# First attention of a Flamingo block on one core: score and value products alternate chunk by chunk

## The edit

The value products of slot s-1, which stood behind all score products of slot s, now stand between them: value chunk c-2 ahead of score chunk c, with the last two value chunks behind the spread sum. The transposition of the maximum now comes after two of the three key projections of the next slot, where it stood ahead of them; the first values projection stands between this transposition and the spreading of the maximum. The sums of squares come after all three values projections, where they stood ahead of the third. On ScalarE the last copy of the values and the square roots of the key norms (`deviations`) change places.

```diff
--- before.py
+++ after.py
@@ -386,6 +386,8 @@
             def scores(s):
                 b, g = divmod(s, NKV)
                 for c in range(KC):
+                    if s and c >= 2:
+                        weigh(s - 1, (c - 2,))
                     n = rows_of(c)
                     if c == 0:
                         pe.wait_ge(k_done, NP * (s + 1))
@@ -457,17 +459,18 @@
                 scores(s)
                 if s:
                     spread_sum(s - 1)
-                    weigh(s - 1, range(KC))
+                    weigh(s - 1, range(KC - 2, KC))
+                if s + 1 < NSLOT:
+                    project_keys(s + 1, (0, 1))
                 turn_max(s)
                 if s + 1 < NSLOT:
-                    project_keys(s + 1, (0, 1))
+                    project_values(s + 1, 0)
                 spread_max(s)
                 if s + 1 < NSLOT:
                     project_keys(s + 1, (2,))
-                    project_values(s + 1, 0)
                     project_values(s + 1, 1)
+                    project_values(s + 1, 2)
                     square_sums(s + 1)
-                    project_values(s + 1, 2)
                 if s and s % NKV == 0:
                     project_out(s // NKV - 1)
             spread_sum(NSLOT - 1)
@@ -692,8 +695,8 @@
                     if s + 1 < NSLOT and i < 2:
                         values(s + 1, i)
                 if s + 1 < NSLOT:
+                    values(s + 1, 2)
                     deviations(s + 1)
-                    values(s + 1, 2)
             copy_sum(NSLOT - 1)
```

## What the kernel has to compute

```python
q = (hidden @ Wq + bq)      # 16 heads of 128
k = (encoder @ Wk + bk)     # 4 heads of 128
v = (encoder @ Wv + bv)
k = jnp.repeat(k, 4, axis=1); v = jnp.repeat(v, 4, axis=1)
q = rmsnorm(q, qn_w); k = rmsnorm(k, kn_w)
scores = einsum('bhsd,bhed->bhse', q, k) * scale + mask
probs = softmax(scores)                     # over the 1444 context rows
out = einsum('bhse,bhed->bhsd', probs, v)
x = x + tanh(g_xattn[0]) * (out @ Wo)
```

## Where the time went without the edit

| | |
|---|---|
| median of the timed runs | 3238.64 us |
| profiled execution: time, span | 3236.07 us, 3234.4 us |
| TensorE matmul busy over the span | 2628.0 us (81%) |
| slots of the first attention: first and last transposition of a maximum (L422) | 138.1 us and 1244.3 us |
| from L422 to the next slot's, slot without a halved clock (637.13 to 670.84 us) | 33.7 us |
| the same, slot with one (601.83 to 637.13 us; mean granted clock 0.90) | 35.3 us |
| TensorE's longest waits, 100 to 1290 us: for GpSimd's sum (L417) | 30.8 us in 14 waits, the longest 17.2 us |

### Profiler output for the unedited kernel

The page is one execution under the profiler, slowest core; times in us unless marked ns, Lnnn a source line. Parts: engine busy times, 40 slices in busy tenths (PEclk is TensorE's granted clock), DMA queues, the critical chain, the costliest instruction groups (busy, mean ns, idle before and its releaser), DMA issues. The chain is left out here.

```text
span 3234.4 us, 49602 instructions
## 1 busy us (share of the span) xinstructions
PE 2628.0 (81%) x19521; PEld 1675.1 (52%) x19521; DVE 2404.3 (74%) x3292; ACT 1676.2 (52%) x1718; POOL 1496.6 (46%) x652
## 2 busy tenths in 40 slices
PE   6899999999999996697983767666776677667689
PEld 3566666666666563485761444444444444444456
DVE  5466666667565754317997999999999999999742
ACT  3333433343343332012335888878888888888720
POOL 0022322232222322002322888888888888888810
PEclk9899999999999998698996998999899989998889
DMA  3000000000000000235865987888788878887620
GB/s 132 1 19 2 19 2 19 2 19 20 2 19 2 1 2 12 104 105 138 201 152 131 165 167 143 154 155 156 140 149 158 158 138 154 157 161 135 118 69 11
DMA packets 783144, 290.30 MB, mean 90 GB/s; under 512 B 714688, under 2 KB 764480, under 8 KB 782528
## 3 DMA queue, kind: packets, MB, share of 16 engines
q1 hardware_dynamic: 782912, 287.14, 43.4%
HBM read 95.69 MB, written 20.58 MB: 36 GB/s over the span
## 5 line engine op out<-in xcount | busy, mean ns | idle before, releaser
L1625 DVE CUSTOM_DVE_ANT_0 a_sc<-a_banks,all_sq 128x1536 f32<-128x1536 f32 (+1 forms) x800 | 1284.8, 1654 | 30.6 <-PE a_banks L1674 27.0
L1562 POOL TENSOR_SCALAR a_pt<-a_pp 128x3072 bf16<-128x3072 uint8 x400 | 1091.0, 2751 | 248.2 <-DMA a_pp<-a_pi 236.3
L1575 ACT ACTIVATE a_pi<-a_sc,a_nb 128x2888 uint8<-128x2888 f32 x400 | 1076.0, 2691 | 248.7 <-DVE a_nb L1593 240.3
L1674 PE MATMUL a_banks<-a_kb,a_qb 128*128 128x512 f16 (+1 forms) x2304 | 632.3, 385 | 391.1 <-DVE a_mx L1625 343.6
L311 POOL TENSOR_TENSOR a_big<-a_big 128x2400 f32<-128x2400 f32 x32 | 168.5, 5266 | 915.4 <-ACT a_big L671 915.4
L1711 PEld LDWEIGHTS a_banks<-a_vb,a_pt 128*128 128x128 bf16 (+1 forms) x9216 | 367.0, 97 | 234.0 <-POOL a_pt L1562 64.7
L1674 PEld LDWEIGHTS a_banks<-a_kb,a_qb 128*128 128x128 f16 x2304 | 166.7, 99 | 570.5 <-DVE a_mx L1625 415.6
L1711 PE MATMUL a_banks<-a_vb,a_pt 128*128 128x16 bf16 (+1 forms) x9216 | 382.2, 171 | 42.9 <-POOL a_pt L1562 42.7
L396 PE MATMUL a_banks<-a_QT,a_KT 128*128 128x400 f32 (+1 forms) x768 | 281.6, 518 | 1.9
L410 PE MATMUL a_banks<-a_big,a_V 128*128 128x400 f32 (+1 forms) x768 | 271.0, 506 | 0.0
L533 DVE SCALAR_TENSOR_TENSOR a_big<-a_banks,a_krs,a_mt 128x400 f32<-128x400 f32 (+1 forms) x384 | 241.2, 633 | 38.2 <-PE a_banks L396 26.4
(11 more groups left out here) (243 smaller groups left out, 3044.7 us busy)
## 6 DMA issues: line engine op xcount, KB each, us to landing
a_cx<-in_ctxT SPq DMA_DIRECT2D x8, 1444.0 KB, 5.9
a_kb<-k_split SPq DMA_DIRECT2D x64, 180.5 KB, 3.7
a_kl<-k_split SPq DMA_DIRECT2D x16, 722.0 KB, 6.6
k_split<-kv_kT SPq DMA_DIRECT2D x44, 256.0 KB, 3.6
kv_ctx<-in_ctxT SPq DMA_DIRECT2D x20, 512.0 KB, 4.4
m_wi<-in_wi SPq DMA_DIRECT2D x8, 1024.0 KB, 8.4
m_wo<-in_wo SPq DMA_DIRECT2D x8, 1024.0 KB, 10.8
a_pp<-a_pi SPq DMA_TRANSPOSE x400, 3.7
```

The costliest lines, as they stand in the source:

```text
L1562: pool.tensor_scalar(pt[:, g], pp[:, g].bitcast(U8).rearrange("p b (q s) -> p b s q", s=2), 1.0, 0.0, ALU.mult, ALU.add).then_inc(conv_don ...
L1575: act.activation(pi[:, g, 0:RK], sc[:, (NR * t + g) % NPAIR, :], ACT.Exp, bias=nb[:, t % 2:t % 2 + 1], scale=1.0, accum_out=sums[:, j % 3, ...
L1625: dve.tensor_tensor_reduce(sc[:, (NR * t + g) % NPAIR, UAT[s]:UAT[s] + w], flat[:, s * 3 * BANK:s * 3 * BANK + w], sq[:, column[t]:column[ ...
L1674: mm = pe.matmul(psum[:, b, 0:w], qb[:, par, g, qt * P:(qt + 1) * P], kb[:, par, at:at + w], start=True, stop=True)
```

## On the chip

New time over old: 1.0096, so slower.

The changed kernel is slower. Its median is 3270.01 us (3266.63 to 3271.21, four runs) against 3237.37 us for the kernel before (3234.57 to 3244.03, four runs). The ratio is 1.0096, with a 95% interval from 1.0078 to 1.0114. That is about 32.6 us more.

A forecast was written before the change was run, and what follows sets the result against it. The prediction took TensorE to bound the slots: 26 us more in 24 plain slots and 27 us in seven with an output projection, sum 53 us, plus 0 to 25 us for the halved clock; 3298 us, range 3268 to 3330 us.

The forecast's parts named there:

- The slots with a projection: Seven slots: TensorE idles 4 us for the square roots, where it was 1.26 us; about 3.9 us more each, 27 us.
- the uncovered maximum tree: In slots with an output projection, the tree behind the last score no longer hides; part of the 3.9 us more per slot.
- The plain slots: Slots without an output projection: transposition starts at +31.7 instead of +29.2 us; each slot grows 1.1 us, 24 slots 26 us.
- the first evacuation: Behind the value copies, table load and square roots: moves from +11.7 to about +12.8 us, leaving TensorE about 1.7 us idle.
- The way from there to the next subtraction: Behind the transposition, a 1.9 us projection replaces 3.2 us of keys.
- TensorE's idle time in a slot before: In a 33.7 us slot at full clock, TensorE idles about 2 us.
- The halved clock: Costs 1.6 us in roughly twelve slots before; at least as often with idle time behind the thin squares, 0 to 25 us more.

## Looking back

### Why the prediction had the side and the largest term right and the total too high

**The outcome and its main cause.** The kernel became 32.6 us slower (3270.01 against 3237.37 us, ratio 1.0096, 1.0078 to 1.0114). The prediction was 3298 us, with a range from 3268 to 3330 us, so the measured time lies 2 us inside the lower end. The two profiled executions differ by 34.5 us, and 28.6 us of that lie in the seven slots with an output projection, which went from 41.14 to 45.23 us. The projection shares a PSUM bank with the sums of squares and must wait for ScalarE's square roots of them. Before, three values projections and the squares kept TensorE busy until 1.26 us ahead of the roots; now no values projection stands behind the squares (2.16 us less work there), the roots come 0.5 us later, and TensorE stood idle for 3.8 us. With the projection in a bank of its own the changed kernel took 3243.16 us, 0.13% above the kernel before (-0.02% to 0.28%), and these slots 41.24 us. The same bank in the kernel before changed it by -0.1% (-0.21% to 0.02%), so the bank alone is not what brought the 27 us.

**The slots with a projection: the wait right, the total in part by luck.** The prediction said that TensorE would idle for 4 us instead of 1.26 us, that the uncovered maximum tree would add 1.1 us, and that each of seven slots would take 3.9 us more, 27 us in all. The trace has 3.8 us of idle time and 4.09 us a slot, 28.6 us in all. The rest is put together otherwise than forecast. Waiting for the maximum costs 0.34 us, not 1.1 us. Three of the seven slots before had run at half clock for some 6 us (42.2 us, against 40.4 us for the four at full clock) and had no wait for the roots, so on average the wait had been 0.7 us. Over the seven slots TensorE's waits in the trace grew by 3.3 us a slot, and TensorE's busy time by 0.8 us, which the prediction had not put into this term. Against the four slots at full clock the slots grew by 4.9 us. With the wait taken away, 3.5 of the 4.0 us that a slot gave back were the wait.

**The plain slots: mechanism right, size too large.** The prediction said 1.1 us more in each of 24 slots, 26 us, since the last score would come later and the maximum tree would be covered only in part. At full clock the slot grew by 0.2 us (33.7 to 33.9 us), 5 us in all. The trace of such a slot shows every link, each a little shorter than forecast. Counted from the start of the subtraction, the first evacuation starts at 12.2 us, not 12.8, and with it the fourth score at 12.9 us, not 13.5, after a wait of 1.06 us where 1.7 us had been forecast. The last score ends at 24.7 us, not 25.4, and the way from there through the maximum tree takes 6.1 us, not 6.3. So the transposition starts at 30.8 us, where 31.7 us had been forecast and 29.2 us had been measured before; the wait for the maximum ahead of it is 0.34 us. The way from there to the next subtraction takes 3.1 us against 4.5 us, which was forecast well. A gain of 1.3 us there stands against a loss of 1.5 us, not of 2.5 us. The prediction also took TensorE's idle time in a slot before as about 2 us; its two waits are 1.04 and 0.18 us. That the uncovered maximum tree is a real but small cost was shown by moving three more value chunks behind the scores: the wait for the maximum went and plain slots at full clock fell from 33.9 to 33.4 us.

**The halved clock: the step that failed.** The prediction took the halved clock before as 1.6 us in roughly twelve slots, 19 us, and added 0 to 25 us because TensorE would drop to 1.2 GHz at least as often. The clock did drop at least as often; what it cost was mis-sized on both sides. Before, beside the first slot, only four plain slots lost 1.6 us each (35.3 us) and three slots with a projection 1.8 us each, with stretches of some 6 us at half clock; six plain slots had stretches of some 3 us and took 33.8 us, hardly longer than the 33.7 us at full clock. After the change the clock was low for longer, 123 us of the attention against 78 us before, yet in the plain slots it cost less: over their full-clock times it added 9.2 us before and 6.4 us after. None of the 24 plain slots has a stretch of 6 us any more in the profiled execution; 20 have one of 3 to 4 us, at 0.15 to 0.3 us each.

What a stretch costs depends on its length and on the slack of the work it falls on. Short ones are nearly free both before and after, as they eat a wait that was there in any case: before, the 1.04 us for GpSimd's sum, and after, the 1.06 us for the first evacuation. A long one outlasts that slack. With the projection in its own bank, one plain slot of the changed kernel had a stretch of about 7 us and took 35.8 us. Two other runs had more expensive ones. With the alternation and the earlier keys alone, a slot took 34.4 us at full clock, 36.0 us with about 3 us at half clock and 37.6 us with 6 to 7 us. With all of the change but the squares ahead of the third values projection, each slot had 6 us or more at half clock and a wait of 1.96 us ahead of the squares; the plain slots took 37.96 us and the kernel 3355.90 us.

The Trainium skill, in TensorE: Matmul & The Clock Gate, section HAM oscillation — how this bites in real kernels, describes a wait that comes round in every tile and throws the array back to the low clock each time. The trace agrees in part: in six of the seven slots with a projection the granted clock stood at 0.50 through most of the 3.8 us of idle time, and in all seven for some microseconds of work behind it. But in the slot that starts at 720.17 us it fell from 1.00 as the squares ended, with the wait only beginning, and in the plain slots it fell behind the squares with no idle time before it, so here the wait did not bring the fall. With the wait taken away the stretch in these slots was 3 to 4 us long, where it had been 7 to 10 us.

The Trainium skill, in ScalarE: Activation LUTs, section What ACT_TABLE_LOAD costs, gives about 1283 ns for the load and some 1380 ns of drain at every switch to a different set. The load is in the trace with 1.28 us, between the exponentials and the square roots, and it is part of why the key norms come so late. Of the drain nothing is seen here: the value copy ends at 665.33 us, the load starts at 665.35 us and the square root at 666.65 us.

**The sum.** Forecast were 26 us in plain slots, 27 us with a projection and some 6 us for the clock, 59 us. Measured in the profiled executions were 28.6 us with a projection and 2.0 us for the plain slots, of which 4.8 us are their growth at full clock and -2.8 us the clock; the other 3.9 of the 34.5 us lie outside the slots. Why the forecast was nearly twice the change is therefore the term of the plain slots, by 21 us, and the clock's term.

**What stays open.** The 0.8 us by which TensorE's busy time grew in the slots with a projection were not taken apart; the halved clock is the likely part, since there was no such slot at full clock after the change. What makes the clock fall in one slot and not in the next with the same instructions was not found, nor why its stretches in the plain slots became shorter.

### What to carry to other kernels

Moving work ahead of one wait takes it from another: one values projection now fills the gap in which TensorE waits for the diagonal form of the maximum, and so one fewer is left for the gap ahead of the output projection, seven times. Before changing an order, look for every wait that the moved work covers, in the rare slots too, and look whether that wait is a true dependence or a shared bank. Size a halved clock by its length and by the slack of the work it falls on: here 3 us of it cost from under 0.1 to 1.6 us.

### What the runs showed of the hardware that was not expected

Two slots with the same instructions in the same execution, and with the same waits of 1.9 us in all, differed by up to 3.1 us (34.5 and 37.6 us), by nothing but the granted clock, in the kernel with the alternation and the earlier keys alone. A stretch of about 3 us at half clock cost 1.6 us in that kernel (36.0 us), 0.15 to 0.3 us in the changed kernel (34.1 to 34.2 against 33.9 us) and under 0.1 us in the kernel before (33.8 against 33.7 us). The clock fell during or just behind the sums of squares in nearly every such slot of the kernel before and of the changed kernel; with the alternation and the earlier keys alone it also fell about 3 us behind the transposition of the maximum in eleven slots. Taking away the idle time ahead of the output projection did not keep the clock up: with the projection in its own bank it was at 0.50 for the first 1.9 us of one of the projections, and in the kernel before the same edit came with a slow stretch on all seven projections.
